# Reordered last steps of attention and routing, written-out expert pairs, and unread matmuls in an attention and mixture-of-experts kernel

**Profiler page.** The page is one execution under the profiler, slowest core; times in us unless marked ns, Lnnn a source line. Parts: engine busy times, 40 slices in busy tenths (PEclk is TensorE's granted clock), DMA queues, the critical chain, the costliest instruction groups (busy, mean ns, idle before and its releaser), DMA issues.

```text
span 825.9 us, 13823 instructions
## 1 busy us (share of the span) xinstructions
PE 769.6 (93%) x4424; PEld 658.7 (80%) x4425; DVE 457.6 (55%) x1101; ACT 323.6 (39%) x530; POOL 305.4 (37%) x319
## 2 busy tenths in 40 slices
PE   5999999966499999999999999899999999999995
PEld 4778878845488889887988889788989879897985
DVE  4768888878565446434643743464365446434351
ACT  3454455525163344414442632363253334423240
POOL 2222666655725053243325043404325052343323
PEclk9999999986599999999999999999999999999998
DMA  9501222233857147152713453355237132232212
GB/s 357 187 23 46 98 97 97 98 123 112 278 137 195 30 71 179 34 109 51 204 33 68 128 107 72 70 148 108 45 72 204 35 49 40 38 59 53 46 32 24
DMA packets 44649, 81.80 MB, mean 99 GB/s; under 512 B 5778, under 2 KB 28634, under 8 KB 44354
## 3 DMA queue, kind: packets, MB, share of 16 engines
q0 software_dynamic: 16576, 26.30, 16.6%
q1 hardware_dynamic: 21124, 36.20, 13.2%
q10 hardware_dynamic: 6912, 18.88, 7.7%
HBM read 55.64 MB, written 26.10 MB: 99 GB/s over the span
## 4 chain that ended last, share of the span: by engine, by line
PE 78%; DVE 7%; issue 5%; POOL 4%; ACT 2%; DMA 1%; DVEq 0%; ACTq 0%; SPq 0%; POOLq 0%
PE ps L580 44%; PE ps L592 21%; PE ps L489 3%; POOL xg L1211 2%; PE ps L564 2%; PE ps L616 2%; PE ps L539 1%; DVE st L848 1%; PE ps L479 1%; DMA rows<-xg 1%; PE ps L531 1%; POOL rs L1193 1%; PE ps L463 1%; DVE h L1041 1%; PE ps L631 1%
## 5 line engine op out<-in xcount | busy, mean ns | idle before, releaser
L1270 POOL DMA_INDIRECT out<-ysb,rowid x67 | 106.2, 1585 | 331.7 <-DVE ysb L1136 295.1
L580 PE MATMUL ps<-xhi,whi 128*128 128x512 f32 x512 | 161.9, 397 | 6.7 <-issue 6.7
L795 ACT ACTIVATE sg<-ps 128x512 f32<-128x512 f32 x128 | 76.5, 598 | 224.7 <-PE ps L580 224.7
L580 PE MATMUL ps<-xhi,wlo 128*128 128x512 f32 x512 | 161.6, 397 | 0.0
L580 PE MATMUL ps<-xlo,whi 128*128 128x512 f32 x512 | 161.0, 395 | 0.0
L1119 DVE TENSOR_TENSOR hf<-ps,sg 128x512 f32<-128x512 f32 x128 | 88.6, 692 | 128.9 <-ACT sg L795 128.9
L592 PE MATMUL ps<-whi,hhi 128*128 128x256 f32 x512 | 144.7, 283 | 0.0
L592 PE MATMUL ps<-wlo,hhi 128*128 128x256 f32 x512 | 143.7, 281 | 0.0
L592 PE MATMUL ps<-whi,hlo 128*128 128x256 f32 x512 | 143.5, 280 | 0.0
L1108 DVE TENSOR_TENSOR hlo<-hf,hhi 128x512 fp32r<-128x512 f32 x128 | 88.6, 692 | 69.8 <-ACT hhi L774 69.8
L580 PEld LDWEIGHTS ps<-xhi,whi 128*128 128x128 f32 x512 | 95.4, 189 | 29.3 <-issue 7.6
(11 more groups left out here) (184 smaller groups left out, 899.5 us busy)
## 6 DMA issues: line engine op xcount, KB each, us to landing
raw<-we ACTq DMA_DIRECT2D x48, 384.0 KB, 4.2
rows<-xg SPq DMA_DIRECT2D x20, 512.0 KB, 3.9
raw<-we SPq DMA_DIRECT2D x16, 384.0 KB, 5.8
xg<-padt SPq DMA_DIRECT2D x8, 532.0 KB, 5.6
out<-X SPq DMA_DIRECT2D x8, 512.0 KB
modb<-modscr SPq DMA_DIRECT2D x8, 384.0 KB, 3.9
X<-x SPq DMA_DIRECT2D x1, 2560.0 KB, 17.9
X<-x SPq DMA_DIRECT2D x3, 512.0 KB, 11.3
```

What stands on the lines that cost most here:

```text
L580: mm = pe.matmul(ps[f % 2 * 2 + n_][:, :], a[:, at:at + P], b_[:, k, :], start=(k == 0 and a is hi and b_ is xhi), stop=(k == KH - 1 and b ...
L795: act.activation(sg[:, f % 2, :], ps[f % 2 * 2][:, :], ACT.Silu).then_inc(sg_r, 1)
L1270: pool.indirect_dma_start(out, bass.IndirectOffsetOnAxis(ap=rowid[:, t:t + 1], axis=0), ysb[:, t, :], None, bounds_check=B * S - 1, oob_is ...
```

**Starting point.**

| what | before |
| --- | --- |
| time, median of 3 | 827.87 us (827.46 to 828.82) |
| profiled execution: time, span | 827.57 us, 825.9 us |
| mean granted TensorE clock | 0.974 |
| TensorE (PE) busy | 769.6 us, 93% |
| DVE, ACT, POOL busy | 457.6, 323.6, 305.4 us |
| PE busy from 178 to 184 us, granted clock | 0.79 of 6 us, 0.61 |
| PE busy from 196 to 202 us, granted clock | 0.87 of 6 us, 0.53 |
| PE busy from 208 to 214 us, granted clock | 0.54 of 6 us, 0.50 |
| PE busy from 260 to 820 us, granted clock | 548.46 of 560 us, 1.00 |
| DMA busy from 208 to 214 us | 0.96 |

**Reference program.**

```python
mod = (silu(c) @ wmod)                       # per batch: sa, ca, ga, sb, cb, gb
h = layernorm(x) * (1 + ca) + sa
q, k, v = split(h @ Wqkv.T + bqkv)           # 32 heads of 8
ctx = (q @ k.T) @ v                          # no softmax
ctx = groupnorm(ctx) * gn_w + gn_b           # per batch and head
x = x + ga * (ctx @ out_w.T + out_b)
h = layernorm(x) * (1 + cb) + sb
logits = h @ gate_w.T                        # top 2 of 8 experts, phi routing
for e in range(8):
    y = silu(h @ w1[e].T) * (h @ w3[e].T)
    out = out + weight[:, e:e + 1] * (y @ w2[e].T)
x = x + gb * out
```

**Patch.** In the last step with a batch of its own the context goes ahead of the logits of the batch two before. DVE's last steps are written as one list in which the last batch's context statistics, group norm and residual stand ahead of the routing of earlier batches. GpSimd does half of a scatter in the step before and the rest behind the group norm; batches 6 and 7 have rows and slots of their own. The experts' pairs are written out instead of looped over, the table holds one number for each pair, and all four are read first. In a tail, the next block's rows are taken after the second half of the hidden values instead of before. In six places TensorE does matmuls into a buffer that nobody reads (12, 18, 4, 8, 8 and 4 of them).

```diff
-SPLIT = 6
+SPLIT = 4
...
 def experts(eng, tab, expert):
-    def pair(e, last):
-        v = [eng.value_load(tab[0:1, bass.ds(e + half, 1)], min_val=0, max_val=128 * 128 * 64 - 1) for half in range(2)]
-        for half in range(2):
-            expert(e + half, half, not (last and half), *blocks_of(v[half]))
-
-    with eng.Fori(0, E // 2 - 1) as m:
-        pair(m * 2, False)
-    pair(E - 2, True)
+    def blocks(v, full, tails):
+        again = ((v >> 2) & 15).with_bounds(min_val=0, max_val=B * S // BLK - 1)
+        return again, v & (NT - 1), full + tails, full * NT + tails
+
+    v = [eng.value_load(tab[0:1, m:m + 1], min_val=0, max_val=32 * 32 * 4096 - 1) for m in range(E // 2)]
+    for m in range(E // 2):
+        full, tails = v[m] >> 17, (v[m] >> 12) & 31
+        again, tail, g0, t0 = blocks(v[m], full, tails)
+        expert(2 * m, 0, True, again, tail, g0, t0)
+        expert(2 * m + 1, 1, m < E // 2 - 1, *blocks(v[m] >> 6, full + again + 1, tails + tail))
@@ TensorE @@
+            def keep_busy(n):
+                for _ in range(n):
+                    pe.matmul(ps[0][:, :], wqh[:, 0, 0:P], hTh[:, 0, :], start=True, stop=True)
...
-                if old:
+                if old and not (cur and not nxt):
+                    logits()
                 if cur:
...
                         pe.matmul(ps[2 + h][:, :], bd[:, h, :], qT[:, h, :], start=True, stop=True).then_inc(c_ps, 1)
+                if old and cur and not nxt:
+                    logits()
...
                 if cur and not nxt:
                     averages()
-                if old and not nxt:
+                    keep_busy(12)
+                if not cur and not prv and old:
+                    keep_busy(8)
                     ranks()
+                    keep_busy(8)
...
                     project(0)
+                    if old and not nxt:
+                        ranks()
                     project(1)
+                if cur and not nxt:
+                    keep_busy(18)
                 if prv:
...
+                if prv and not cur:
+                    keep_busy(4)
+                    ranks()
...
             turn(0)
+            keep_busy(4)
             pe.wait_ge(tab_r, 1)
             experts(pe, tab, expert)
@@ ScalarE, tail @@
                     high_half(0, 4)
+                    high_half(1, NF)
                     turned(g + 1)
-                    high_half(1, NF)
@@ VectorE @@
+            def last_steps():
+                context_stats(B - 1)
+                keep_averages(B - 1)
+                layer_stats(B - 2, 0, ln2_l, B + 1, bn2)
+                keep_logits(B - 3)
+                two_best(B - 3)
+                routing(B - 3)
+                routed(B - 3, 1)
+                residual(B - 1)
+                layer_stats(B - 1, 0, ln2_l, B + 2, bn2)
+                shift_rows(B - 2, 1, scale_rows(B - 2, 1))
+                low_chunk(0)
+                shift_rows(B - 1, 0, scale_rows(B - 1, 0))
+                keep_logits(B - 2)
+                two_best(B - 2)
+                routing(B - 2)
+                low_chunk(1)
+                routed(B - 2, 0)
+                for n in range(2, 5):
+                    low_chunk(n)
+                keep_logits(B - 1)
+                two_best(B - 1)
+                routing(B - 1)
+                low_chunk(5)
+                routed(B - 1, 1)
@@ VectorE, behind the table @@
-            low_chunk(NCH - 1)
+            for n in range(6, NCH):
+                low_chunk(n)
@@ VectorE, tail @@
                     mult(1, NF, 5)
+                    low_half(1)
                     turned(g + 1)
-                    low_half(1)
@@ GpSimd @@
-                if isinstance(i, int) and i == B - 1:
+                if isinstance(i, int) and i == B - 2:
+                    scatter(i - 2, q, 0, SPLIT)
+                elif isinstance(i, int) and i == B - 1:
 
                     roots(i - 1, None, i + 3)
-                    pool.wait_ge(scat, 16 + (i - 2) * 128)
-                    scatter(i - 2, q, 0, SPLIT)
+                    scatter(i - 3, 1 - q, SPLIT)
                     roots(i, None, i + 4)
-                    scatter(i - 2, q, SPLIT)
+                    scatter(i - 2, q)
```

More of the change, by code:

```diff
@@ L88, in has @@
     return not isinstance(b, int) or 0 <= b < B
-def blocks_of(v):
-    again = ((v >> 2) & 15).with_bounds(min_val=0, max_val=B * S // BLK - 1)
-    return again, v & (NT - 1), (v >> 6) & 127, v >> 13
 def experts(eng, tab, expert):
-    def pair(e, last):
-        v = [eng.value_load(tab[0:1, bass.ds(e + half, 1)], min_val=0, max_val=128 * 128 * 64 - 1) for half in range(2)]
-        for half in range(2):
-            expert(e + half, half, not (last and half), *blocks_of(v[half]))
-    with eng.Fori(0, E // 2 - 1) as m:
-        pair(m * 2, False)
-    pair(E - 2, True)
+    def blocks(v, full, tails):
[7 more added lines that the diff above has]
+        expert(2 * m + 1, 1, m < E // 2 - 1, *blocks(v[m] >> 6, full + again + 1, tails + tail))
 def adaln_moe_kernel(nc, x, modc_in, modb_in, attp, cst, we, out):
@@ L209, in adaln_moe_kernel @@
         kv = sb("kv", [P, NJ, 2 * D], stack=att)
-        slot_last = sb("slot_last", [P, 2 * NJ], I32, stack=att)
+        slot_last = [sb(f"slot_last{n}", [P, 2 * NJ], I32, stack=att) for n in range(2)]
+        h2_mid = sb("h2_mid", [P, NJ, RW], stack=att)
         att.close()
@@ L273, in adaln_moe_kernel @@
         ident = c("ident")
-        h2_last = kv[:, :, :].rearrange("p a b -> p (a b)")[:, 0:NJ * RW].rearrange("p (a b) -> p a b", a=NJ)
+        h2_last = [t.rearrange("p a b -> p (a b)")[:, 0:NJ * RW].rearrange("p (a b) -> p a b", a=NJ)
+                   for t in (h2_mid[:, :, :], kv[:, :, :])]
         def routed_rows(b, q):
-            return h2_last if isinstance(b, int) and b == B - 1 else h2[q]
+            return h2_last[b - (B - 2)] if isinstance(b, int) and b >= B - 2 else h2[q]
         def xb(b, off=0, n=NJ * D):
@@ L311, in slots @@
         def slots(b, q):
-            return slot_last if isinstance(b, int) and b == B - 1 else slot[q]
+            return slot_last[b - (B - 2)] if isinstance(b, int) and b >= B - 2 else slot[q]
         def pad(eng, e):
@@ L449, in step, with logits @@
                         mm.then_inc(t1_ps, 1)
-                if cur:
-                    pe.wait_ge(bd_r, i + 1)
-                if old:
+                def logits():
                     hold(pe, h2T_r, (i - 1) * 2)
@@ L459, in step @@
                 if cur:
+                    pe.wait_ge(bd_r, i + 1)
+                if old and not (cur and not nxt):
+                    logits()
+                if cur:
                     pe.wait_ge(qT_r, i * 2 + 2)
@@ L732, in step @@
                     first_norm(i + 2)
[L733 to L736, removed]
                 if last and i == B - 1:
                     high_chunks((0,))
-                if last and i == B:
-                    high_chunks((3, 4))
+                if old and last and i != B:
+                    exponents(i - 2)
                 if last and i == B + 1:
@@ L743, in step @@
                 if last and i == B - 1:
-                    wait(act, scat, 16 + (i - 2) * 128)
-                    second_norm(i - 1, q)
+                    second_norm(B - 2, q)
                     high_chunks((1, 2))
+                    second_norm(B - 1, 1 - q)
                 if prv:
@@ L751, in step @@
                 if last and i == B:
-                    high_chunks((5, 6, 7))
+                    exponents(i - 2)
+                    high_chunks((3, 4, 5, 6, 7))
             steps(act, step, -1, B + 1, 2, B - 3)
@@ L784, in refill @@
                 def refill(n):
-                    if not isinstance(e, int):
+                    if e + 2 < E:
                         hold(act, wp_l, (e + 1) * NCH + n + 1)
@@ L1001, in low_chunk, with scale_rows, shift_rows, residual @@
                 low_weights(0, n, n + 1).then_inc(wp_l, 1)
+            def scale_rows(b, q):
+                dve.wait_ge(xn2_r, b + 1)
+                h = routed_rows(b, 1 - q)[:, :, 0:D]
+                dve.tensor_tensor(h, h, modb[1 - q][:, 1:2, :].broadcast_to([P, NJ, D]), ALU.mult).then_inc(md_l, 1)
+                return h
+            def shift_rows(b, q, h):
+                dve.wait_ge(md_l, b + 1)
+                dve.tensor_tensor(h, h, modb[1 - q][:, 2:3, :].broadcast_to([P, NJ, D]), ALU.add).then_inc(h2_r, 1)
+            def residual(i):
+                for n in range(2):
+                    dve.wait_ge(o_ps, i * 2 + n + 1)
+                    dve.tensor_tensor(xb(i, n * 2 * D, 2 * D), ps[2 + n][:, :], xb(i, n * 2 * D, 2 * D), ALU.add)\
+                       .then_inc(x1_r, 1)
+                hold(dve, x1_r, i * 2 + 2)
             def step(i, q):
                 cur, nxt, prv, old, nx2 = has(i), has(i + 1), has(i - 1), has(i - 2), has(i + 2)
-                last = not nxt
                 if prv:
```

(48 more changed lines are left out.)

**Estimate beforehand.** A last-batch chain over DVE, GpSimd and ACT was taken to bound the transition, TensorE the experts. Transition 5.5, loop 3 and tails 3 sum to 11.5 us, so 827.9 becomes 816.4 us, 811 to 823 in 8 cases of 10.

**Effect.** The edit saved 0.83% of the run time.

The changed kernel takes 821.51 us (median of 4 runs, 821.07 to 822.16) against 828.35 us before (4 runs): a ratio of 0.9917, 95% interval 0.9903 to 0.9931, so 6.8 us less, with the whole interval below 1. The forecast was 816.4 us. The profiled execution of the kernel before (827.57 us) is one of its quicker ones: twenty-two others, taken beside the experiments, lie between 827.39 and 829.92 us. Differences between traces can therefore come out up to 1.5 us smaller than those between medians.

What follows compares the result with a forecast made beforehand.

Steps and rivals of the forecast that it cites:

- The experts: Expert part, bound by TensorE: 3 us from dropping the loop over pairs and 3 us from the tails.
- the loop: Expert pairs: without the loop over pairs, 3 of the 3.9 us of TensorE issue waits go.
- the tails: Experts' tails: with the low half ahead of the next block's rows, 3 of 3.6 us idle go.
- The transition: Last context matmul to first expert matmul: 5 us earlier, 1 us from the clock, 0.5 us given back; sum 5.5 us.
- the group norm 4 us earlier: Transition: no longer behind the scatters, with statistics done ahead of the layer statistics, the norm comes 4 us earlier.
- the load of the first rows: Transition, a limit on the gain: the first block's rows wait for the sixth low chunk and a busy DMA.
- The price of four reads: Ahead of the first expert: four table reads, not two, give back about 0.5 us.
- The clock: Before the first expert: clock stood at 0.50, first pair took 1.22 us against 0.63; holding it gives about 1 us.
- Code met for the first time: Written-out experts, four times as long: two entries per expert could each cost a 1.3 us issue wait; held unlikely.
- way to the other side: Written-out experts: 16 x 1.3 = 21 us added against 8.5 gained, giving 840 us; held unlikely, slower 0.07.

**Why the prediction was right in direction and range, and 5 us too low.**

**The main cause of the gain** is idle time of TensorE at the three boundaries between pairs of experts, 3.9 us before and none after. With the pairs alone written out, 4.6 us went at these boundaries in the trace, and the kernel went from 828.7 to 825.2 us. Most of it was the reads: the loop read two numbers of a table at the start of each pair. With everything changed but two reads put back at each pair's start the time was 825.1 us instead of 821.5, and 3.2 of the 4.6 us were back, at the boundary without a tail all (1.43 of 1.42). The other 1.4 us, 0.7 at each of the two boundaries where the loop jumped back, were not traced to one cause. The tails' new order adds 0.76 us for each of three.

**The experts: right, with sizes off.** For the loop 3 us were forecast, of 3.9 us idle; the trace gained 4.3 to 4.6. All the idle time went, and some 0.26 us more at each boundary: idle time is counted from the end of the last matmul, 0.28 us after its start, while such matmuls start 0.12 us apart in a row, and the first pair behind a wait takes 0.73 us instead of 0.63. For the tails 3 of 3.6 us were forecast and 2.3 came: DVE's second low half now starts right behind ACT, but TensorE still waits 0.5 us for it in each tail. Together 6.6 us against the forecast 6. That the time stayed in the range of 811 to 823 us, 1.5 us from its end, rests on this half of the sum alone.

**The transition: wrong, and this is the step that failed.** Of the way from the last batch's context to the first expert the prediction said "I put the first expert matmul 5 us earlier". It came 1.4 us later, at 222.25. The estimate of the group norm 4 us earlier held (4.3), and the residual came 5.85 us sooner. But the lead was carried to the end of a chain that it does not reach. The last logits came 1.9 us sooner and the table 1.0 us, as TensorE and DVE had other work in front at each station. And the load of the first rows, named as a limit but not followed through, was issued 2.8 us later, because the sixth low chunk, which it waits for, had been put behind the last routing. TensorE's reads of the table stand behind these rows and started 0.8 us later than before. With the loop, its table and the old tails put back, so that only the transition's edits were left, the kernel took 828.9 us, a ratio of 1.0006 to before.

**Behind that bound stood a second one.** With the load put ahead of that chunk the rows reached TensorE 3.1 us sooner, and the time was 821.7 us, no better. The first expert matmul then waited for the table, only 0.85 us sooner than before (216.26 against 217.11), and its four reads, and came 1.0 us behind the last of them. Taking two reads off as well shortened the way from the table to the first matmul from 5.1 to 3.6 us; the reads put back at the pairs then cost 3.1 us, and the time was 822.4.

**The price of four reads: right here, but not in general.** The forecast was 0.5 us for the two more reads. In the changed kernel four reads took 2.8 us from the first start to the last end, two took 2.3 us in the kernel before: 0.5 us, by luck, for each read was shorter (0.31 to 0.52 us against 0.85 and 1.02). In the kernel with the pairs alone written out the reads took 4.0 us, the first expert matmul came 1.3 us later, and with the low clock the second block 2.55 us later.

**The clock: right in size, by another way.** The first expert pair took 0.73 us instead of 1.22, and against the later start of 1.4 us the second block started only 0.1 us later: 1.3 us gained, 1 forecast. But the clock was not held. It fell at 194 us, in an idle stretch of 3.4 us, and was granted at 0.50 until 214, was at 1.00 while TensorE stood idle up to 218, at 0.50 again up to 221, and back at 1.00 from 222. Transposes of the first rows and four unread matmuls, back to back, stood ahead of this last rise. Without the unread matmuls the kernel took 825.2 us: they are worth 3 to 4 us. The new order had to have them to come out even: without them the second block started at 249.17, against 247.18 with the pairs alone written out, where the same four reads stand behind the old order.

**Code met for the first time: not seen.** The prediction's way to the other side, 16 waits of 1.3 us for written-out code, did not come. It also called this code four times as long; the kernel before already holds the code of four experts, two in the loop and the last pair behind it, so eight are twice as long. The profile's instruction queues carry more packets, 57 against 37, but TensorE has no issue wait after the first expert. The packets after:

```profile
q8 instruction: 24, 0.39, 0.2%
q14 instruction: 33, 0.27, 0.1%
```

**Reads and branches.** At the first boundary of the kernel before each read took 0.30 us, and the two started 0.7 us apart. The Trainium skill's "DMA: Bandwidth & Descriptors", section "Latency and other measured facts", gives `tensor_load` a floor of about 600 ns; the trace's 0.30 us lies under it and decides here; only the distance of the two starts is near the page's figure. The Trainium skill's "Advanced Engine Details and Errata", section "Control Flow Timing", puts a branch at about 51 ns and a compare with a branch at about 108 ns. By that the loop's end is too cheap for idle times of 1.2 to 1.35 us; with the pairs written out and two reads at each the time came back in full at the third boundary, which agrees, but not the 0.7 us at each of the other two.

**What to carry to other kernels.**

A step made sooner pays only as far as it is last at each later meeting point: follow it to the end of the stage, through every queue that now has other work in front, and check what else was pushed behind it (here one low chunk held a load 2.8 us longer). Numbers that a sequencer reads for control have a price where its engine is what is waited for: at TensorE's pair boundaries two reads cost 0.9 to 1.4 us, and ahead of the first expert the first matmul came 1.0 to 1.2 us behind the last read. Two reads ahead of the first expert and the rest at a place where TensorE waits for something else anyway was not tried. Unread matmuls in waits were worth 3 to 4 us here, but the clock fell in a gap between them: with 3.4 us of idle time left after 191.8 it was at half from 196 to 214, through the unread matmuls that stood there.

**What was not expected of the hardware.**

A table read on TensorE's sequencer took about 0.30 us at the first two pair boundaries, but ahead of the first expert 0.85 and 1.02 us in the kernel before and 0.91 and 1.05 us with the rows loaded sooner and two reads. The load on the DMA does not explain it: the profile gives its engines a busy share of 1.02 and 0.94 in these two stretches, and of 1.09 in the changed kernel, where four reads took 0.31 to 0.52 us. Other engines read the same table within a few us; whether that makes it slower was not tried.

GpSimd's power for the last batch's second norm, an operation on 128x4 elements, took 1.89 us after, while DVE ran its two large operations, a product and a sum, on rows in SBUF (188.19 to 190.68), and 1.08 us before, when DVE had small operations there. In the changed kernel itself the same power for batch 6 took 1.07 us at 179.89, beside small operations. In the timeline after:

```profile
188.19 1.22 DVE L1021 TENSOR_TENSOR h_mid<-h_mid,modb 128x1024 f32<-128x1024 f32 x1
188.58 0.92 POOL L1232 TENSOR_SCALAR ve<-mv 128x4 f32<-128x4 f32 x1 [1.76 <-DVE nm L871]
189.45 1.23 DVE L1026 TENSOR_TENSOR h_mid<-h_mid,modb 128x1024 f32<-128x1024 f32 x1
189.69 1.89 POOL L1234 TENSOR_TENSOR rs<-ve,C 128x4 f32<-128x4 f32 x1 [0.18 <-POOL ve L1232]
```

The step ahead of it took 0.92 us instead of 0.25. The two cost 1.5 us, and 0.7 us of that came back as GpSimd was free sooner, so 0.8 us of the lead went on the way to the last norm. The Trainium skill's "GPSIMD Engine Reference", section "Specifications", says that GpSimd shares its SBUF interface with VectorE and meets contention from instructions with two SBUF inputs; the durations fit that, and no run here took DVE's work away to show it.
